# New order of the first projection and of xT's casts, one attention tile turned by DMA, and a reordered VectorE sequence in an attention-plus-FFN kernel

**Trace summary.** One profiled execution on the slowest core, in us unless ns is written; L12 is line 12 of the kernel. 1 busy time (PEld: TensorE's weight loads), 2 busy tenths in 40 slices (PEclk: granted clock), 3 DMA queues, 4 the chain that ended last, 5 costly groups with the idle time before them and its releaser, 6 DMA issues.

```text
span 203.0 us, 3045 instructions
## 1 busy us (share of the span) xinstructions
PE 197.6 (97%) x1128; PEld 98.0 (48%) x1128; DVE 129.8 (64%) x302; ACT 90.7 (45%) x152; POOL 63.2 (31%) x66
## 2 busy tenths in 40 slices
PE   7899999999999999999999999999999999999994
PEld 2349964544444444454444444454444444544453
DVE  1778899899722878678822588687844692126322
ACT  4488797699100445846400254747600541054000
POOL 1398987629920212000950123000640230000000
PEclk9999999999999999999999999999999999999999
DMA  5999302984262052892062122885001147000022
GB/s 186 341 425 418 136 2 55 284 196 93 66 244 103 0 102 56 259 259 53 2 258 103 52 52 57 157 254 108 3 38 65 26 79 190 20 0 0 3 103 103
DMA packets 32367, 25.12 MB, mean 124 GB/s; under 512 B 28000, under 2 KB 28256, under 8 KB 31072
## 3 DMA queue, kind: packets, MB, share of 16 engines
q1 hardware_dynamic: 32352, 24.93, 41.4%
HBM read 13.91 MB, written 4.19 MB: 89 GB/s over the span
## 4 chain that ended last, share of the span: by engine, by line
PE 86%; DVE 8%; DMA 2%; ACT 2%; issue 1%; SPq 0%; DVEq 0%
PE big L272 27%; PE big L273 27%; PE big L274 27%; DMA ctx_sb<-in_ctxT 2%; DVE row_max L716 2%; DVE wup_lo L793 1%; DVE stats L770 1%; DVE x L767 1%; PE big L365 1%; DVE y_hl L781 1%; PE big L418 1%; DVE yT L787 1%; PE big L420 1%; PE big L315 1%; PE big L319 1%
## 5 line engine op out<-in xcount | busy, mean ns | idle before, releaser
L582 ACT ACTIVATE x<-x,neg_mean 128x512 f32<-128x512 f32 x16 | 11.5, 720 | 57.4 <-DVE neg_mean L776 57.3
L957 POOL TENSOR_TENSOR rstd<-var,minus_half 128x1 f32<-128x1 f32 x16 | 11.7, 728 | 54.1 <-DVE neg_mean L776 53.9
L945 POOL TENSOR_TENSOR xT_lo<-xT_sb,xT_hi 128x1024 f16<-128x1024 f32 x8 | 16.9, 2133 | 35.2 <-ACT xT_hi L539 35.2
L837 DVE SCALAR_TENSOR_TENSOR base<-big,base 128x512 f32<-128x512 f32 (+1 forms) x17 | 11.2, 660 | 24.1 <-PE big L274 24.1
L273 PE MATMUL big<-attnT,xT_hi 128*128 128x512 f16 (+2 forms) x84 | 26.5, 323 | 0.0
L274 PE MATMUL big<-attnT,xT_lo 128*128 128x512 f16 (+2 forms) x84 | 26.4, 323 | 0.0
L272 PE MATMUL big<-attnT,xT_hi 128*128 128x512 f16 (+2 forms) x84 | 26.4, 323 | 0.0
L273 PE MATMUL big<-wdown_lo,hT_hi 128*128 128x512 f16 (+1 forms) x68 | 24.9, 366 | 0.0
L272 PE MATMUL big<-wdown_hi,hT_hi 128*128 128x512 f16 (+1 forms) x68 | 24.9, 366 | 0.0
L274 PE MATMUL big<-wdown_hi,hT_lo 128*128 128x512 f16 (+1 forms) x68 | 24.9, 366 | 0.0
L272 PE MATMUL big<-wexp_hi,yT 128*128 128x512 f16 x64 | 24.3, 379 | 0.2 <-issue 0.2
(11 more groups left out here) (130 smaller groups left out, 337.1 us busy)
## 6 DMA issues: line engine op xcount, KB each, us to landing
x_sb<-in_x SPq DMA_DIRECT2D x4, 1024.0 KB, 5.5
out<-base SPq DMA_DIRECT2D x15, 256.0 KB, 2.4
xT_sb<-in_xT SPq DMA_DIRECT2D x3, 1024.0 KB, 4.9
ctx_sb<-in_ctxT SPq DMA_DIRECT2D x4, 512.0 KB, 5.9
wexpg<-in_Wexpg SPq DMA_DIRECT2D x1, 1040.0 KB, 12.1
xT_sb<-in_xT SPq DMA_DIRECT2D x2, 512.0 KB, 7.7
wup<-in_WupT SPq DMA_DIRECT2D x1, 1024.0 KB, 14.1
wdown<-in_WdownT SPq DMA_DIRECT2D x1, 1024.0 KB, 8.6
```

Of the source, the lines that this page charges most:

```text
L582: nc.scalar.activation(x2[:, t, :], x2[:, t, :], ACT.Identity, bias=neg_mean2[:, b, t:t + 1]).then_inc(x2_centred, 1)
L837: nc.vector.scalar_tensor_tensor(out=base[:, t, cols], in0=to[:, cols], scalar=1 / W_SCALE**2, in1=base[:, t, cols], op0=ALU.mult, op1=ALU ...
L945: nc.gpsimd.tensor_tensor(xT_lo[:, half, :], xT_sb[:, half, :], xT_hi[:, half, :], ALU.subtract).then_inc(xT_split, 1)
L957: nc.gpsimd.tensor_tensor(rstd2[:, b, t:t + 1], var2[:, b, t:t + 1], minus_half[:, 0:1], ALU.pow).then_inc(rstd2_ready, 1)
```

**Old kernel.**

- time, median of 3 runs: 205.29 us (205.25 to 205.68)
- the profiled execution's own time: 205.04 us
- its span in the profile: 203.0 us
- TensorE busy: 197.6 us (97%)
- VectorE busy: 129.8 us (64%)
- ScalarE busy: 90.7 us (45%)
- GpSimd busy: 63.2 us (31%)
- granted TensorE clock: 1.00

**Task.**

```python
# B = 4, L = D = 512, C = 256, H = 128, 8 experts, top 2
def attention(n, ctx):                     # n = layernorm(x)
    query = einsum('bnc,dc->bnd', ctx, Wq) + bq
    key = einsum('bnc,dc->bnd', ctx, Wk) + bk
    attn = softmax(einsum('bnd,bmd->bnm', query, key), axis=-1)
    return einsum('bln,bmn->blm', n, attn)

def ffn(y):                                # y = layernorm(x)
    rw = softmax(top_k(einsum('bsd,ed->bse', y, W_gate), 2)[0])
    shared = relu(y @ W_up.T) @ W_down.T
    return shared + sum(rw, -1, keepdims=True) * (y @ W_expert)

x = x + attention(layernorm(x), ctx)
x = x + ffn(layernorm(x))
```

**Change tried.**

- The load of ctx for batch 0 is issued by ScalarE's queue as its first instruction, not by SyncE's behind the load of wqkb.
- The first projection finishes its key part (512 columns) first and the two query parts behind it; the same 18 matmuls are done.
- The cast of xT's second half in batch 0 moves from ScalarE to VectorE, between the maxima of tiles 0 and 1.
- In batch 0 attention tile 3 is no longer normalized, turned by four TensorE transposes and split; it is scaled and split into `attn` and turned by one DMA transpose, which SyncE issues ahead of the loads of wup, xT(1) and wdown. The mix of columns 256 to 511 of tiles 0 and 1 is done in two quarters, and the second waits for that DMA.
- `energies(1, (0,))` comes before `turn_y_first(0)`.
- In batch 0, `y_low` of tile 2 is done between the sum and the statistics of residual 3.
- The last tile of the last `down` is done and stored in three parts (256, 128, 128 columns) instead of two (256, 256).

```diff
--- before.py
+++ after.py
@@ -192,12 +196,13 @@
         def times_sent(b, t):
             return b + (t >= TURNED_Y)
 
+        LAST = slice(D - P, D)
         halves = (slice(0, KT // 2), slice(KT // 2, KT))
 
         def down_parts(b, t):
 
             if b == B - 1 and t == LT - 1:
-                return (slice(0, D // 2), high(t)), (slice(D // 2, D), low(0))
+                return (slice(0, D // 2), high(t)), (slice(D // 2, D // 2 + P), low(0)), (slice(D - P, D), low(1))
             return ((slice(0, D), high(t)),)
 
         block = es.enter_context(nc.Block())
@@ -238,14 +243,16 @@
                         sp.wait_ge(out_ready, b * LT + t + h + 1)
                         sp.dma_start(out[b, :, t, cols], base[:, t, cols]).then_inc(out_stored[t], 16)
 
             sp.dma_start(wqkb[:], WqkbT).then_inc(wqk_in, 16)
-            load_ctx(0)
             load_ctx(1)
 
             sp.dma_start(xT_sb[:, halves[0], :], xT[0][:, halves[0], :]).then_inc(xT_in, 16)
             sp.dma_start(xT_sb[:, halves[1], :], xT[0][:, halves[1], :]).then_inc(xT0b_in, 16)
             load_x(0)
             sp.dma_start(wexpg[:], Wexpg).then_inc(wexp_in, 16)
+            sp.wait_ge(attn0_split, 1)
+            sp.dma_start_transpose(attnT[:, :, LAST], attn[:, KT - 1, :]).then_inc(attnT0_in, 16)
             sp.dma_start(wup[:], WupT).then_inc(wup_in, 16)
             load_xT(1)
             sp.dma_start(wdown[:], WdownT).then_inc(wdown_in, 16)
@@ -263,7 +270,7 @@
             store(B - 2, (2, 3))
             store(B - 1, (0, 1, 2, 3))
             for t in range(LT):
-                sp.wait_ge(out_stored[t], (B + (t == LT - 1)) * 16)
+                sp.wait_ge(out_stored[t], (B + 2 * (t == LT - 1)) * 16)
 
         @block.tensor
         def _(pe):
@@ -301,7 +308,7 @@
                 pe.wait_ge(qk_split, b * 2)
                 for m in tiles:
                     if b == 1:
-                        pe.wait_ge(turned_split, KT)
+                        pe.wait_ge(turned_split, KT - 1)
                     else:
                         pe.wait_ge(out_ready, (b - 2) * LT + m + 1)
                     rows = slice(m * P, m * P + P)
@@ -310,29 +317,33 @@
 
             def project_first():
 
-                def hi_hi(c):
-                    for i, cols, to in first_parts:
-                        pe.matmul(to[:, cols], wqk_hi[:, c, i, :], ctx_hi[0][:, c, cols], start=(c == 0), stop=False)
-                def lo_hi(c):
-                    for i, cols, to in first_parts:
-                        pe.matmul(to[:, cols], wqk_lo[:, c, i, :], ctx_hi[0][:, c, cols], start=False, stop=False)
+                def part(n, w, x, c, first=False, last=False):
+                    i, cols, to = first_parts[n]
+                    return pe.matmul(to[:, cols], w[:, c, i, :], x[:, c, cols], start=first, stop=last)
+                hi, lo = ctx_hi[0], ctx_lo[0]
                 pe.wait_ge(ctx0a_hi_ready, 1)
                 pe.wait_ge(wqk_hi_ready, 1)
-                hi_hi(0)
+                for n in range(3):
+                    part(n, wqk_hi, hi, 0, first=True)
+                pe.wait_ge(ctx0b_hi_ready, 1)
+                part(0, wqk_hi, hi, 1)
                 pe.wait_ge(wqk_split, 1)
-                lo_hi(0)
-                pe.wait_ge(ctx0b_hi_ready, 1)
-                hi_hi(1)
-                lo_hi(1)
+                for c in range(CT):
+                    part(0, wqk_lo, hi, c)
+                for n in (1, 2):
+                    part(n, wqk_hi, hi, 1)
                 pe.wait_ge(ctx_split, 1)
-                for i, cols, to in first_parts:
-                    pe.matmul(to[:, cols], wqk_hi[:, 0, i, :], ctx_lo[0][:, 0, cols], start=False, stop=False)
+                part(0, wqk_hi, lo, 0)
+                for n in (1, 2):
+                    part(n, wqk_lo, hi, 0)
                 pe.wait_ge(ctx_split, CT)
-                for i, cols, to in first_parts:
-                    pe.matmul(to[:, cols], wqk_hi[:, 1, i, :], ctx_lo[0][:, 1, cols],
-                              start=False, stop=True).then_inc(proj0_ready, 1)
+                part(0, wqk_hi, lo, 1, last=True).then_inc(proj0_ready, 1)
+                for n in (1, 2):
+                    part(n, wqk_lo, hi, 1)
+                    part(n, wqk_hi, lo, 0)
+                    part(n, wqk_hi, lo, 1, last=True).then_inc(proj0_ready, 1)
 
             def energies_first():
                 def high_part(m):
@@ -377,9 +388,15 @@
                 return product(low(t)[:, cols], lambda k: xT_hi[:, k, rows], lambda k: xT_lo[:, k, rows],
                                lambda k: attnT[:, k, cols], lambda k: attnT[:, KT + k, cols], KT)
 
-            def mix_first(tiles):
-                pe.wait_ge(turned_split, KT)
-                for t in tiles:
+            def mix_first():
+                pe.wait_ge(turned_split, KT - 1)
+                for t in (0, 1):
+                    mix_product(t, slice(2 * P, 3 * P))
+                pe.wait_ge(attnT0_in, 16)
+                for t in (0, 1):
+                    mix_product(t, LAST).then_inc(mix_ready, 1)
+                for t in (2, 3):
                     mix_product(t, slice(2 * P, D)).then_inc(mix_ready, 1)
 
             def mix(b, tiles):
@@ -442,8 +459,11 @@
                 for t in tiles:
                     rows = slice(t * P, t * P + P)
                     for cols, to in down_parts(b, t):
                         if to is low(0):
                             pe.wait_ge(base_ready, b * LT + 1)
+                        elif to is low(1):
+                            pe.wait_ge(base_ready, b * LT + 2)
                         product(to[:, cols], lambda k: hT_hi[:, k, rows], lambda k: hT_lo[:, k, rows],
                                 lambda k: wdown_hi[:, k, cols], lambda k: wdown_lo[:, k, cols], KT).then_inc(down_ready, 1)
 
@@ -461,7 +481,8 @@
             turn_first(0)
             project_second_low()
 
-            pe.wait_ge(xT_hi_ready, 2)
+            pe.wait_ge(xT_hi_ready, 1)
+            pe.wait_ge(xT0b_hi_ready, 1)
             pe.wait_ge(turned_hi_ready, 1)
             for t in range(2):
                 for k in range(KT):
@@ -481,13 +502,13 @@
             mix_product(0, slice(P, 2 * P))
             mix_product(1, slice(P, 2 * P))
             turn_first(2)
-            turn_first(3)
             mix_product(2, slice(P, 2 * P))
             pe.wait_ge(exp_ready, 4)
             mix_product(3, slice(0, 2 * P))
-            mix_first((0, 1, 2, 3))
+            mix_first()
+            energies(1, (0,))
             turn_y_first(0)
-            energies(1, (0, 1, 2))
+            energies(1, (1, 2))
             turn_y_first(1)
             energies(1, (3,))
             expert(0, (0, 1))
@@ -533,9 +554,8 @@
                 act.wait_ge(xT_in, b * 16 + 16)
                 if b >= 1:
                     act.wait_ge(mix_ready, b * LT)
-                for n, h in enumerate(halves):
-                    if b == 0 and n == 1:
-                        act.wait_ge(xT0b_in, 16)
+                for h in halves if b >= 1 else halves[:1]:
                     nc.scalar.copy(xT_hi[:, h, :], xT_sb[:, h, :]).then_inc(xT_hi_ready, 1)
 
             def qk_high_first():
@@ -553,8 +573,10 @@
 
             def exps(b, m):
                 act.wait_ge(neg_max_ready, b * KT + m + 1)
-                if b == 1:
+                if b == 1 and m < KT - 1:
                     act.wait_ge(turned_ready, m + 1)
+                elif b == 1:
+                    act.wait_ge(attn0_split, 1)
                 if b >= 2:
                     act.wait_ge(attn_split, (b - 2) * KT + m + 1)
                 nc.scalar.activation(ex[:, m, :], energy_bank(b, m)[:], ACT.Exp, bias=neg_max[:, b, m:m + 1],
@@ -569,8 +591,14 @@
                 nc.scalar.mul(attnT[:, 0:KT, m * P:(m + 1) * P], turned_bank(m)[:].rearrange("p (k c) -> p k c", k=KT),
                               A_SCALE).then_inc(turned_hi_ready, 1)
 
+            def attn_high_first(m):
+                act.wait_ge(row_scale0_ready, 1)
+                nc.scalar.mul(attn[:, m, 0:D], ex[:, m, :], row_scale[:, 0, m:m + 1]).then_inc(attn0_hi_ready, 1)
             def attn_high(b, m):
                 act.wait_ge(row_scale_ready, b)
+                if b == 1 and m == KT - 1:
+                    act.wait_ge(attnT0_in, 16)
                 if b >= 2:
                     act.wait_ge(attnT_in, (b - 1) * KT * 16)
                 nc.scalar.mul(attn[:, m, 0:D], ex[:, m, :], row_scale[:, b, m:m + 1]).then_inc(attn_hi_ready, 1)
@@ -629,6 +657,7 @@
                 act.wait_ge(scaled, n)
                 nc.scalar.copy(hi, w).then_inc(ready, 1)
 
+            nc.scalar.dma_start(ctx_sb[0][:], ctxT[0]).then_inc(ctx_in[0], 16)
             act.wait_ge(wqk_in, 16)
             nc.scalar.mul(wqk_hi[:], wqk, W_SCALE).then_inc(wqk_hi_ready, 1)
             nc.scalar.mul(bias_scaled[:], bias, W_SCALE).then_inc(bias_ready, 1)
@@ -646,9 +675,8 @@
             turned_high(1)
```

(46 more changed lines are left out.)

**Forecast.** TensorE is busy 97% of the span, but VectorE and ScalarE release it in the first 40 us, where the change acts. Up-projection 0.3 us later, 0.2 us back at the end: +0.1 us, so 205.4 us, range 204.8 to 206.0.

**Effect.** Run time stayed within half a per cent, up by 0.26%.

| | before | after |
|---|---|---|
| time, median of 17 runs each | 205.40 us (205.04 to 205.90) | 205.94 us (205.50 to 206.37) |
| the profiled execution's own time | 205.04 us | 206.11 us |
| its span | 203.0 us | 204.0 us |
| TensorE / VectorE / ScalarE / GpSimd busy | 197.6 / 129.8 / 90.7 / 63.2 us | 198.5 / 130.5 / 89.2 / 62.8 us |
| granted TensorE clock | 1.00 | 1.00 |

The ratio after to before is 1.0026, 95% interval 1.0018 to 1.0035: slower by a quarter of a per cent, 0.54 us. The two traces differ by 1.0 us of span, because the trace of before is of one of its quickest executions (205.04 us, median 205.40) and the trace of after of one a little above its median (206.11 us, median 205.94). The traces tell where time goes; the medians tell how much.

What follows compares the result with a forecast made beforehand.

Steps and rivals of the forecast that it cites:

- no change as the likeliest case: Whole kernel: time within 0.2% of the kernel before, given a chance of 0.50.
- the side that got a chance of 0.28: Whole kernel: the changed kernel is slower, given a chance of 0.28.
- the first term of the sum: Kernel start: projection order, earlier ctx load and cast taken off ScalarE start the first exponential some 0.7 us earlier.
- today it waits for the cast: Before the first exponential: in the kernel before, it waits for the cast that ends at 11.71 us.
- The lead that is spent before the first residual: Up to first residual: VectorE's added cast (about 0.7 us) delays turned_low of tile 2; residual about 23.4 us, 0.2 later.
- y_low(2) inside residual 3: Before the up-projection: moving it delays ScalarE's y_hl of tile 3 by about 0.7 us; VectorE waits about 0.2 us.
- its 0.3: Up-projection start: predicted about 0.3 us later than in the kernel before.
- The tail: Kernel end: the last addition halves from 0.42 us, giving about 0.2 us back.

**Why the prediction came out as it did.**

The prediction was 205.4 us with a range of 204.8 to 206.0, a sum of +0.1 us and no change as the likeliest case; measured were 205.94 us against 205.40 us, slower by 0.54 us or 0.26%. The time lies in the range, near its upper edge, and on the side that got a chance of 0.28. That it lies in the range is in part luck: the first term of the sum came out with the wrong sign, and the width of the range covered it.

**The main cause is the queue of one load.** ctx's first load, moved from SyncE's queue to ScalarE's to start 0.47 us earlier, landed later, and so did wqkb, which was issued at the same moment as before: wqkb took 4.4 us to land instead of 2.7, and the first cast of ctx started at 5.35 us instead of 4.73. With this load alone put back in the changed kernel, the time was 205.32 us against 205.23 us for the kernel before (ratio 0.9997, 0.9983 to 1.0011, where the whole change gave 1.0026, 1.0018 to 1.0035), and the trace moved by 0.94 us from the first exponential on. With this load alone moved in the kernel before, the time was 205.67 us against 205.43 us (ratio 1.0009, 1.0001 to 1.0018). Both show the direction, the second barely clear of noise. The sizes, about 0.6 us and 0.2 us, are not equal, and why is open; the new order of the projection may make the late load dearer. The 0.94 us are more than the medians give: 0.67 us of them are the projection's later start, and 0.27 us slower matmuls in it, which differ from one execution to the next and which no run ties to the load.

**The step that failed** was "the new projection order, the earlier load of ctx and the cast taken off ScalarE let the first exponential start some 0.7 us earlier". It counted the load's earlier issue as a gain and put its cost to wqkb at nothing. In the changed kernel the first exponential came 0.32 us later (11.93 us against 11.61). With the load back on SyncE's queue it came 0.62 us earlier (10.99 us), close to the forecast: the projection order and the cast gave the lead, and the load took it away. Nearly all of the lead was the projection's. The kernel before and the changed kernel with the load put back start VectorE's first row maximum, which the exponential needs, at these times:

```profile
10.56 0.69 DVE L716 TENSOR_REDUCE row_max<-big 128x1 f32<-128x512 f32 x1 [0.17 <-PE big L344]
```

```profile
10.08 0.69 DVE L744 TENSOR_REDUCE row_max<-big 128x1 f32<-128x512 f32 x1 [0.17 <-PE big L356]
```

That is 0.48 us earlier, and only the other 0.14 us can be the cast. The prediction's "today it waits for the cast" was a wait of 0.14 us. How the loads delay each other is not shown. That ctx, and what SyncE issues behind wqkb, compete with wqkb is argued from the landing times, not seen packet by packet. The Trainium skill, page "DMA: Bandwidth & Descriptors", section "Issuing engines are not separate DMA queues", says that loads issued by different engines run on the same 16 DMA engines and interleave, so that a second issuer saves only issue time; the trace agrees with 0.47 us saved at the issue. The 1.7 us lost at wqkb's landing go beyond what the section states.

**The lead that is spent before the first residual** was sized rightly. The prediction had turned_low(2) near 20.6 us, the mix of its last quarters from about 21.35 us and the first residual at about 23.4 us. With the load put back they came at 20.41, 21.15 and 23.37 us. In the changed kernel itself all three are 0.93 to 0.94 us later. The stretch from the first exponential to the first residual is 0.78 us longer than before, and so, with the load put back, the gain of 0.62 us at the exponential ends as a loss of 0.16 us at the residual.

**A second chain was missed.** The prediction gave the first residual to VectorE and TensorE alone. GpSimd's xT_lo waits for VectorE's cast, the scaling of wexp waits for xT_lo, and rstd1 for that; rstd1 ended at 24.19 us, within about 0.1 us of the mix of tile 0. Turning attention tile 3 by TensorE again changed nothing (ratio 1.0028, 1.0018 to 1.0039), with the residual held by GpSimd at 24.19 us. With GpSimd allowed to start after ScalarE's half of the cast it got worse (1.0066, 1.0052 to 1.0079): VectorE's cast then took 1.79 us instead of 0.68 beside GpSimd's subtraction, and the residual came 13.16 us after the first exponential instead of 12.38. The numbers of the prediction survived the missing chain by luck, because the two chains end together.

**y_low(2) inside residual 3** was to cost about 0.2 us of VectorE's wait. The stretch from the first residual to the up-projection grew from 16.31 to 16.57 us, and with y_low(2) put back (and the load) it was 16.34 us. That is 0.23 us in the trace, too little to show in the time (ratio 0.9994, 0.9983 to 1.0005). The prediction's own terms, 0.2 us at the residual and 0.2 us here, add up to 0.4 us at the up-projection and not to its 0.3.

**The tail** was to give about 0.2 us back. It gave 0.4 us: from the last matmul to the end of the span, 2.65 to 2.73 us in the six traces with three parts, and 3.10 and 3.16 us in the two with two parts. 0.13 us of it is the shorter addition (0.29 us instead of 0.42). The rest, about 0.3 us, lies in the store behind it and the shorter last matmul. The prediction took half the columns for half the addition's time.

So without the load the sum, taken from the traces of quick executions of both kernels, is 0.62 earlier, 0.78 later, 0.26 later and 0.44 earlier: 0.02 us earlier, and the measured ratio of 0.9997 fits it.

**What to carry to other kernels.**

A load issued earlier on a second queue need not arrive earlier, and it can delay the load that the first instruction waits for: read each load's time to landing and what waits for it, before moving it. Before a part of the work is moved to a busy engine, follow every engine that waits for it, GpSimd's long chains too, up to where they join the critical path; an edit that shortens one of two chains that end together is worth nothing. Between VectorE and GpSimd, a wait that looks needless can be what keeps a VectorE cast from running beside a GpSimd instruction.

**What the runs showed of the hardware that was not expected.**

- Two loads issued at the same moment on two queues: wqkb (257 KB) took 4.4 to 4.6 us to land in all five traces with ctx on ScalarE's queue, and 2.7 to 2.9 us in the three with all loads on SyncE's. ctx itself, though issued 0.47 us earlier, came later: its first cast started at 5.05 to 5.35 us against 4.73 to 4.93.
- VectorE's cast of 128x1024 from float32 to float16 took 0.68 us, and 1.79 us in both traces where GpSimd's subtraction had started before it; it ended 0.54 to 0.56 us after the subtraction.
- The ten warming matmuls at the start took 4.44 to 4.45 us in the five traces with ctx on ScalarE's queue and 3.64 to 3.90 us in the three others. The first four matmuls of the projection in its new order took 0.82 us in the two traces with ctx on SyncE's queue, and 0.90, 0.92, 1.16 and 1.27 us in the four others. The granted clock reads 1.00 in all of them. Here is the projection's start in the trace of the kernel before with the load moved alone, where its first three matmuls take 1.01 us instead of the 0.61 us of the kernel before. Why the fast pace comes later there, and whether the load has to do with it, is open.

```profile
1.17 4.45 PE L451 MATMUL big<-zeros 128*128 128x512 f16 x10 [1.17 <-DVE zeros L840]
6.03 1.01 PE L314 MATMUL big<-ctx_hi,wqk_hi 128*128 128x512 f16 x3 [0.40 <-ACT wqk_hi L633]
```
